# Type one-hots ahead of the source keys on VectorE, in the scatter stage of a graph network kernel

## The chip, the cores and the metric

The kernel runs on one core of one Trainium2 chip. The metric is the device time of one execution in microseconds (us). The engines of the core are TensorE (PE), VectorE (DVE), ScalarE (ACT), GpSimd (POOL) and SyncE (SP); each works through its own queue of instructions in order, and semaphores tie the queues together. A copy or a transfer that an engine issues runs on the DMA engines and reports its end on a semaphore.

## The reference

There are 6250 nodes with 256 features and 106,250 edges, sorted by destination. The first layer sends weighted half rows along the edges both ways and takes means; the second multiplies gathered rows with rows of a table of 500 relations.

```
row, col = src, dst
x_fwd = segment_sum(w * x[col, :128], row) / max(deg_row, 1)
x_bwd = segment_sum(w * x[row, 128:], col) / max(deg_col, 1)
x = layernorm(x + concat(x_fwd, x_bwd))
m = clifford_linear(x[src] * rel[edge_type], msg_w, msg_b) * sigmoid(rel[edge_type] @ gate_w.T + gate_b)
h = segment_sum(m * (deg_src[src] * deg_dst[dst]) ** -0.5, dst)
x = layernorm(x + clifford_linear(x + h, upd_w, upd_b))
```

## The kernel before

The edges are padded into 880 tiles of 128, so that a tile touches one block of 128 destination nodes. Four tiles are a group, and there are 220 groups. The kernel walks them three times. The walk of interest is the first, here the scatter stage: it computes `x_fwd`'s messages and writes them to DRAM (`rows_by_source`) in the order of their source, so that the next stage can sum them in runs. The second walk (gathering half rows of `x` by source, L606) and the third (gathering rows of the first layer's result, L625) follow.

In the scatter stage each engine has its own list for group n, and the order of work on each is the order of the code, with no scheduler:

- SP loads the edges' records (destination, source, weight, type), L465, four small transfers a group, and isn't held back by the other engines.
- DVE runs `forward`: `keys` of group n+1 (L1111 to L1126; the one that matters is L1118, the one-hot of the destination within its block, 128x512), then `positions` of group n (L1144 to L1149: where each row goes, `scatter_idx`), then for group n+1 `source_blocks` (L1131), `source_keys` (L1138: the source number written behind each row in `out_rows`) and `early_onehots` (L1155, four instructions: which relation type each edge of two tiles has).
- PE runs for group n: the counts behind the positions (L1552, L1557), the transposes of the next group's one-hot (`turn_onehots`, L1546, waits for L1118), the spread of its types (L1574), the products that pick the destination rows (`dst_rows`, L1594) and those that pick relation rows (`early_rows`, L1585, 24 matmuls, wait for L1155 of the same group).
- ACT copies between them (L719 the turned one-hot, L696 the types, which L1155 reads), weighs the rows into `out_rows` (`weigh_rows`, L728), keeps the relation rows (L703) and issues their store to DRAM (L706).
- POOL does nothing but issue the scatters: four indirect DMAs a group (L591), after `scatter_idx`, the keys and the weighed rows of the group are there.

`out_rows` has DEEP = 4 buffers. The key is written into the buffer of group n+1, which group n-3 used, so L1138 waits until the four scatters of group n-3 have landed:

```python
            def source_keys(k, m, peel=False):
                i, q = k * (DEEP // 2) + m // 2, m % 2
                if not peel:
                    dve.wait_ge(rows_stored[m], k * (16 * UNROLL))
```

The wait of `early_onehots` is for the copied types of its own group and for the relation rows of the group two before, whose one-hots had the same buffer.

Of the kernel before, what the change touches and what calls it, by code (L numbers as in the profile page):

```python
# [15 lines left out]
IN_FORWARD = (2, 2)  # L16
# [8 lines left out]
def build_gnn(nc, x, src, dst, edge_type, edge_weight, rel, msg_w, msg_b, upd_w, upd_b, gate_w, gate_b, out):  # L25
# [57 lines left out]
    with ExitStack() as ctx:  # L83
# [327 lines left out]
        def tiles(ap, n):  # L411
            return ap.rearrange("p (s c) -> p s c", s=n)
# [548 lines left out]
        def _(dve):  # L961
# [132 lines left out]
            def field(i, q, f):  # L1094
                return records[:, ds(i * (8 * UNROLL) + 4 * UNROLL * q, 4 * UNROLL)].rearrange(
                    "p (s f) -> p s f", f=4)[:, :, f]

            def bcast(ap, n=P):

                return ap.unsqueeze(2).broadcast_to([P, ap.shape[1], n])  # L1100

            def every(ap, n=UNROLL):

                return ap.unsqueeze(1).broadcast_to([P, n, ap.shape[1]])

            def keys(i, q):

                n = i * 2 + (q + 1)
                dve.wait_ge(rec_in, i * (32 * UNROLL) + 32 * UNROLL)
                local = field(i, q, 0)  # L1110
                dve.tensor_tensor(local, local, tile_base[:, ds(i * (2 * UNROLL) + q * UNROLL, UNROLL)],  # L1111
                                  ALU.subtract).then_inc(local_ready, 1)
                dve.wait_ge(local_ready, n)
                dve.tensor_scalar(not_neg[:, :], local, 0.0, None, ALU.is_ge).then_inc(not_neg_ready, 1)
                dve.wait_ge(src_int_ready, n)
                dve.tensor_scalar(src_block[:, :], src_int[q][:, :], P.bit_length() - 1, None,
                                  ALU.arith_shift_right).then_inc(src_block_ready, 1)
                dve.tensor_tensor(tiles(onehot[q][:, :], UNROLL), every(iota_free[:, :]), bcast(local),  # L1118
                                  ALU.is_equal).then_inc(onehot_ready, 1)
                dve.wait_ge(not_neg_ready, n)  # L1120
                dve.scalar_tensor_tensor(out=valid[q][:, :], in0=local, scalar=float(P), in1=not_neg[:, :],
                                         op0=ALU.is_lt, op1=ALU.mult).then_inc(valid_ready, 1)
                dve.wait_ge(src_block_ready, n)
                dve.wait_ge(valid_ready, n)

                dve.scalar_tensor_tensor(out=block_rel[:, :], in0=src_block[:, :], scalar=float(NB), in1=valid[q][:, :],  # L1126
                                         op0=ALU.subtract, op1=ALU.mult).then_inc(block_rel_ready, 1)

            def source_blocks(q, n):
                dve.wait_ge(block_rel_ready, n)  # L1130
                dve.tensor_tensor(tiles(block_onehot[q][:, :], UNROLL), every(iota_block[:, :]), bcast(block_rel[:, :], NBX),  # L1131
                                  ALU.is_equal).then_inc(block_onehot_ready, 1)
# [5 lines that stand above are left out]
                dve.scalar_tensor_tensor(out=tiles(out_rows[m], UNROLL)[:, :, H + 1], in0=field(i, q, 1), scalar=FAR,  # L1138
                                         in1=valid[q][:, :], op0=ALU.subtract, op1=ALU.mult).then_inc(key_ready, 1)

            def positions(m, n):
                q = m % 2
                dve.wait_ge(ranked, n)
                dve.tensor_tensor(ranked_sb[:, :], rank_bank[:, 0:UNROLL * NBX], block_onehot[q][:, :],  # L1144
                                  ALU.mult).then_inc(ranked_copied, 1)
                dve.wait_ge(ranked_copied, n)
                dve.tensor_reduce(position[:, :], tiles(ranked_sb[:, :], UNROLL), AX_X, ALU.add).then_inc(position_ready, 1)
                dve.wait_ge(position_ready, n)
                dve.tensor_copy(scatter_idx[m][:, :], position[:, :]).then_inc(scatter_idx_ready, 1)  # L1149

            def early_onehots(q, e, num):
                dve.wait_ge(early_copied, e + 1)
                dve.wait_ge(early_rows_done, e)
                for k in range(RK):
                    eq = dve.tensor_scalar(early_onehot[q][:, k * num * P:(k + 1) * num * P], types_early[0:RT, 0:num * P],  # L1155
                                           iota_type[0:RT, k:k + 1], None, ALU.is_equal)
                eq.then_inc(early_onehot_ready, 1)

            def forward(k, m, last=False, peel=False):
                n, q = k * DEEP + (m + 1), m % 2  # L1160
                following = not (last and m == DEEP - 1)
                if following:
                    keys(k * (DEEP // 2) + (m + 1) // 2, 1 - q)
                positions(m, n)
                if following:
                    source_blocks(1 - q, n + 1)
                    source_keys(k + (m + 1) // DEEP, (m + 1) % DEEP, peel=peel and m < DEEP - 1)
                    early_onehots(1 - q, n + 1, IN_FORWARD[1 - q])

            def run_lengths():  # L1170
                dve.wait_ge(src_counted, 1)
# [33 lines left out]
            early_onehots(0, 1, IN_FORWARD[0])  # L1205
            run_lengths()
            forward(0, 0, peel=True)
            run_selection()
            forward(0, 1, peel=True)
            run_tables()  # L1210
            for m in range(2, DEEP):
                forward(0, m, peel=True)
# [264 lines left out]
            last, q = BATCHES - 1, (BATCHES - 1) % 2  # L1477
# [354 lines left out]
```

## Time and profile before

| | us |
|---|---|
| median of 3 runs | 3667.71 |
| lowest and highest of them | 3663.22, 3668.36 |
| the profiled execution's own time | 3657.01 |
| its span, first to last instruction | 3655.2 |
| first scatter issued (L591) | 70.88 |
| last scatter issued | 1206.13 |

The profile is of one execution. Its times count from the first instruction of the span; the scatter stage is the stretch from about 70 to 1207 us, nearly a third of it.

### The profile page before, as it was taken

To read this page: it belongs to the slowest core of one execution; us is meant where nothing else is said; L and a number is where in the kernel's file an instruction comes from. 1 tells how busy PE (TensorE), PEld (TensorE's weight loads), DVE (VectorE), ACT (ScalarE), POOL (GpSimd) and SP (SyncE) were. 2 spreads that over 40 slices of the span, in tenths; PEclk is the share of its full clock that TensorE was granted. 3 is DMA by queue.
4 is the path that set the end of the run, shared out by engine and by line. 5 is a ranking of instruction groups with operands and counts; after the bars stand their busy time and mean duration, and the time that the engine had idled before them with its cause. 6 is when DMAs were issued, how large, how long until landed. Compare 5 with 4: busy or idle time off the path is not lost.

```text
span 3655.2 us, 96944 instructions
## 1 busy us (share of the span) xinstructions
PE 2880.0 (79%) x22380; PEld 2325.7 (64%) x22381; DVE 2636.7 (72%) x9263; ACT 1481.6 (41%) x5473; POOL 2585.7 (71%) x2666
## 2 busy tenths in 40 slices
PE   7989888999988677777777777558878777777776
PEld 4888877888877566666666666435555544444445
DVE  7666666666666566666666666788888888787788
ACT  3656655566656444444444444541111111111105
POOL 4777777777777777777777777347777777777770
PEclk9999999999999899999999999879999999999999
DMA  5333333333332455555555555356666666666662
GB/s 144 109 106 104 106 105 106 103 107 106 106 104 97 124 143 144 142 143 143 142 144 141 140 145 140 112 153 177 176 176 178 172 176 178 176 176 172 174 181 73
DMA packets 375749, 506.45 MB, mean 139 GB/s; under 512 B 186608, under 2 KB 234296, under 8 KB 375596
## 3 DMA queue, kind: packets, MB, share of 16 engines
q0 software_dynamic: 98736, 234.36, 23.5%
q1 hardware_dynamic: 207465, 178.27, 17.5%
q10 hardware_dynamic: 69520, 93.50, 7.2%
q8 instruction: 10, 0.16, 0.0%
q14 instruction: 18, 0.15, 0.0%
HBM read 345.52 MB, written 160.33 MB: 138 GB/s over the span
## 4 chain that ended last, share of the span: by engine, by line
issue 23%; DMA 21%; POOL 17%; SPq 17%; DVE 13%; PE 4%; DVEq 2%; ACT 1%; POOLq 0%; ACTq 0%
POOL ring L606 15%; DMA ring<-scaled_nodes,gather_idx 15%; SPq L465 9%; SPq L416 6%; DMA records<-edge_records 5%; DVE product L1389 4%; DVE acc L1403 2%; POOL rows_by_source L591 1%; DVE ring L1377 1%; DMA rows_by_source<-ring,scatter_idx 1%; DVE product L1394 1%; SPq L452 1%; PE bank L1585 1%; POOL ring L625 1%; DVE stats L1302 1%
## 5 line engine op out<-in xcount | busy, mean ns | idle before, releaser
L625 POOL DMA_INDIRECT ring<-scaled_nodes,gather_idx x880 | 858.3, 975 | 374.7 <-issue 363.1
L591 POOL DMA_INDIRECT rows_by_source<-ring,scatter_idx x880 | 866.6, 985 | 285.6 <-issue 186.9
L1585 PE MATMUL bank<-rel_parts,acc 125*128 125x258 bf16 x7920 | 961.3, 274 | 122.7 <-DVE acc L1155 121.5
L606 POOL DMA_INDIRECT ring<-in_x_dram,gather_idx x880 | 838.0, 952 | 286.0 <-issue 285.1
L1585 PEld LDWEIGHTS bank<-rel_parts,acc 125*128 125x128 bf16 x7920 | 756.1, 98 | 268.9 <-DVE acc L1155 162.8
L1760 PE MATMUL bank<-product,onehot_w 128*128 128x257 f32 x1760 | 503.7, 409 | 177.4 <-DVE product L1389 173.5
L1760 PEld LDWEIGHTS bank<-product,onehot_w 128*128 128x128 f32 x1760 | 293.3, 195 | 295.4 <-issue 199.2
L1727 PE MATMUL bank<-rel_parts,ring 125*128 125x257 bf16 x2640 | 380.7, 280 | 90.7 <-DVE ring L1377 90.7
L886 ACT CAST gather_idx<-records 128x4 int32 (+1 forms) x220 | 43.3, 197 | 973.9 <-DMA ring<-scaled_nodes,gather_idx 973.9
L1239 DVE TENSOR_TENSOR acc<-acc,bank 128x129 f32 x880 | 255.5, 290 | 243.8 <-PE bank L1648 156.6
L1403 DVE TENSOR_TENSOR acc<-acc,bank 128x257 f32 x880 | 368.7, 419 | 72.2 <-PE bank L1760 15.7
L1727 PEld LDWEIGHTS bank<-rel_parts,ring 125*128 125x128 bf16 x2640 | 246.3, 100 | 226.4 <-DVE ring L1377 163.0
L1155 DVE TENSOR_SCALAR acc<-types_early,iota_type 125x256 bf16<-125x256 bf16 (+1 forms) x1760 | 371.5, 291 | 7.2 <-ACT types_early L696 4.1
L703 ACT COPY product<-bank 128x258 f32<-128x258 f32 x660 | 225.4, 377 | 366.0 <-PE bank L1585 352.3
L798 ACT ACTIVATE ring<-ring,weight 128x128 f32<-128x128 f32 x880 | 281.3, 390 | 214.6 <-DMA ring<-in_x_dram,gather_idx 199.3
L1389 DVE TENSOR_TENSOR product<-ring 128x257 f32<-128x257 f32 x660 | 243.3, 424 | 141.7 <-DMA ring<-scaled_nodes,gather_idx 131.1
L1657 PE MATMUL bank<-ring,product 128*128 128x129 f32 x2200 | 300.7, 284 | 0.0
L728 ACT ACTIVATE ring<-bank,weight 128x128 f32<-128x128 f32 x880 | 252.2, 371 | 50.7 <-issue 29.5
L1138 DVE SCALAR_TENSOR_TENSOR ring<-records,valid 128x4 f32<-128x4 f32 x220 | 37.8, 172 | 325.0 <-DMA rows_by_source<-ring,scatter_idx 324.9
L1657 PEld LDWEIGHTS bank<-ring,product 128*128 128x128 f32 x2200 | 265.0, 192 | 3.7
L1648 PE MATMUL bank<-ring,onehot_w 128*128 128x129 f32 x1760 | 242.0, 280 | 25.8 <-ACT ring L798 24.9
L1594 PE MATMUL bank<-nodes,onehot_w 128*128 x1760 | 252.0, 286 | 0.0
(220 smaller groups left out, 4002.4 us busy)
## 6 DMA issues: line engine op xcount, KB each, us to landing
ring<-early_relation_rows SPq DMA_DIRECT2D x220, 387.0 KB
ring<-rows_by_source SPq DMA_DIRECT2D x220, 325.0 KB
early_relation_rows<-product ACTq DMA_DIRECT2D x220, 258.0 KB
early_relation_rows<-product ACTq DMA_DIRECT2D x220, 129.0 KB
records<-edge_records SPq DMA_DIRECT2D x880, 2.0 KB
rows_by_source<-ring,scatter_idx POOLq DMA_INDIRECT x880
ring<-in_x_dram,gather_idx POOLq DMA_INDIRECT x880
ring<-scaled_nodes,gather_idx POOLq DMA_INDIRECT x880
```

Of the source, the lines that this page charges most:

```text
L465: sp.dma_start(records[:, ds(i * (8 * UNROLL) + 4 * (q * UNROLL + s), 4)], rec_dram[ds(offsets[s], P), :]).then_inc(rec_in, 16)
L591: pool.indirect_dma_start(row_dram, bass.IndirectOffsetOnAxis(ap=scatter_idx[m][:, s:s + 1], axis=0), out_rows[m][:, s * W0:(s + 1) * W0], ...
L606: pool.indirect_dma_start(xg[q][:, s * H:(s + 1) * H], None, x_halves, bass.IndirectOffsetOnAxis(ap=gather_idx[q][:, s:s + 1], axis=0)).th ...
L625: pool.indirect_dma_start(hg[q][:, s * W1:(s + 1) * W1], None, h_dram, bass.IndirectOffsetOnAxis(ap=gather_idx[q][:, s:s + 1], axis=0)).th ...
L798: scaled = act.mul(xs[q][:, s * W0:s * W0 + H], xg[q][:, s * H:(s + 1) * H], weight[q][:, s:s + 1])
L1155: eq = dve.tensor_scalar(early_onehot[q][:, k * num * P:(k + 1) * num * P], types_early[0:RT, 0:num * P], iota_type[0:RT, k:k + 1], None, ...
L1389: dve.tensor_tensor(product[q][:, here], hg[q][:, here], rg[q][:, here], ALU.mult).then_inc(tile_product_ready, 1)
L1403: dve.tensor_tensor(here, here, bank[s % SUM_BANKS][:, 0:C + 1], ALU.add).then_inc(acc1_added, 1)
L1585: mm = pe.matmul(banks[t][:, 0:W1], early_onehot[q][:, c0:c0 + P], rel_part[part][:, k * W1:(k + 1) * W1], start=(part == 0 and k == 0), s ...
L1657: mm = pe.matmul(run_bank[q], run_onehot[q][:, j * P:(j + 1) * P], run_rows[q][:, j * W0:j * W0 + H + 1], start=(j == 0), stop=(j == RUN - 1))
L1727: mm = pe.matmul(row_bank[q][t][:, 0:C + 1], type_onehot[q][:, c0:c0 + P], rel_part[part][:, k * W1:k * W1 + C + 1], start=(part == 0 and ...
L1760: pe.matmul(bank[s % SUM_BANKS][:, 0:C + 1], onehot_w[q][:, s * P:(s + 1) * P], product[q][:, s * W1:s * W1 + C + 1], start=True, stop=Tru ...
```

## The change

The calls of `early_onehots` and `source_keys` in DVE's `forward` change places. No instruction is added or taken away, and the calls ahead of the first group stay as they were. All other engines have the same instructions in the same order.

```diff
                 positions(m, n)
                 if following:
                     source_blocks(1 - q, n + 1)
+                    early_onehots(1 - q, n + 1, IN_FORWARD[1 - q])
                     source_keys(k + (m + 1) // DEEP, (m + 1) % DEEP, peel=peel and m < DEEP - 1)
-                    early_onehots(1 - q, n + 1, IN_FORWARD[1 - q])
```

The first place is DVE's queue in the loop over the groups, where L1138 waits. Its rows before, from the block one-hot (L1131) of one group to the destination one-hot (L1118) of the next; ISA and REGISTER_ALU rows prepare waits and addresses:

```order
L1131 TENSOR_TENSOR block_onehot<-iota_block,block_rel 128x200
L1138 ISA
L1138 SCALAR_TENSOR_TENSOR ring<-records,valid 128x4
L1152 REGISTER_ALU
L1155 TENSOR_SCALAR acc<-types_early,iota_type 125x256 x4
L1111 ISA
L1111 TENSOR_TENSOR records<-records,tile_base 128x4
L1113 REGISTER_ALU
L1114 TENSOR_SCALAR not_neg<-records 128x4
L1116 TENSOR_SCALAR src_block<-src_int 128x4
L1118 TENSOR_TENSOR onehot<-iota_free,records 128x512
```

and the same stretch in the changed kernel:

```order
L1131 TENSOR_TENSOR block_onehot<-iota_block,block_rel 128x200
L1152 REGISTER_ALU
L1155 TENSOR_SCALAR acc<-types_early,iota_type 125x256 x4
L1138 ISA
L1138 SCALAR_TENSOR_TENSOR ring<-records,valid 128x4
L1111 ISA
L1111 TENSOR_TENSOR records<-records,tile_base 128x4
```

The four L1155 have moved from behind the waiting L1138 to ahead of it, and L1118 is now four instructions nearer to L1138.

The second place is DVE's queue in the first groups, written out ahead of the loop, where L1138 has nothing to wait for:

```order
 L1149 CAST scatter_idx<-position 128x4
 L1131 TENSOR_TENSOR block_onehot<-iota_block,block_rel 128x200
-L1138 SCALAR_TENSOR_TENSOR ring<-records,valid 128x4
-L1155 TENSOR_SCALAR acc<-types_early,iota_type 125x256 x4
+L1155 TENSOR_SCALAR acc<-types_early,iota_type 125x256 x4
+L1138 SCALAR_TENSOR_TENSOR ring<-records,valid 128x4
 L1179 COPY runs<-bank 50x2
```

Here the key of the next group comes behind the type one-hots and whatever they wait for.

## Rows read from the trace of the kernel before

**Rows 1.** Costliest groups: line, engine, operation | busy us, mean ns | idle before, releaser

```profile
L591 POOL DMA_INDIRECT rows_by_source<-ring,scatter_idx x880 | 866.6, 985 | 285.6 <-issue 186.9
L1138 DVE SCALAR_TENSOR_TENSOR ring<-records,valid 128x4 f32<-128x4 f32 x220 | 37.8, 172 | 325.0 <-DMA rows_by_source<-ring,scatter_idx 324.9
```

**Rows 2.** Busy us (x instructions) by stretch: PE, PEld, DVE, ACT, POOL; clock, DMA share, GB/s

```profile
600.00:800.00 200.00, 180.72 (x1799) 161.29 (x1797) 130.96 (x586) 120.38 (x433) 152.43 (x157) 1.00 0.36 105
```

**Rows 3.** Waits of POOL, 84 to 1207 us: us in total, times, longest

```profile
POOL rows_by_source L591 <- issue: 184.4, 605, 0.3
POOL rows_by_source L591 <- DVE scatter_idx L1149: 49.1, 161, 0.3
POOL rows_by_source L591 <- ACT ring L728: 33.0, 104, 1.6
```

**Rows 4.** Instructions by line, first and last start; the x488 and x496 up to 700 us

```profile
L591 POOL DMA_INDIRECT rows_by_source<-ring,scatter_idx x880: 963/968/1575, 70.9 to 1206.1; - x176
...
L591 POOL DMA_INDIRECT rows_by_source<-ring,scatter_idx x488: 963/968/1575, 70.9 to 699.8; - x163
...
L728 ACT ACTIVATE ring<-bank,weight x496: 360/368/401, 68.8 to 696.8; 128x128 f32<-128x128 f32 x166
```

**Rows 5.** Timeline of a group: start, length, engine, line [idle before, releaser]

```profile
699.80 0.97 POOL L591 DMA_INDIRECT rows_by_source<-ring,scatter_idx  x1 [0.30 <-issue]
...
702.66 0.17 DVE L1138 SCALAR_TENSOR_TENSOR ring<-records,valid 128x4 f32<-128x4 f32 x1 [1.49 <-DMA rows_by_source<-ring,scatter_idx]
...
702.85 0.95 DVE L1155 TENSOR_SCALAR acc<-types_early,iota_type 125x256 bf16<-125x256 bf16 x4
...
703.63 1.01 POOL L591 DMA_INDIRECT rows_by_source<-ring,scatter_idx  x1 [0.30 <-issue]
...
703.72 0.15 DVE L1111 TENSOR_TENSOR records<-records,tile_base  x1
...
704.06 0.68 DVE L1118 TENSOR_TENSOR onehot<-iota_free,records 128x512 bf16<-128x512 f32 x1
...
704.79 0.37 ACTq L706 DMA_DIRECT2D early_relation_rows<-product  x1
...
704.95 0.97 POOL L591 DMA_INDIRECT rows_by_source<-ring,scatter_idx  x1 [0.31 <-issue]
...
706.12 2.85 PE L1585 MATMUL bank<-rel_parts,acc 125*128 125x258 bf16 x24
```

**Rows 6.** Waits of PE, 200 to 1180 us

```profile
PE bank L1546 <- DVE onehot L1118: 99.3, 169, 1.6
```

**Rows 7.** POOL in one stretch: us, busy us (x instructions), clock, DMA share, GB/s

```profile
84.00:1207.00 1123.00, 857.46 (x872) 1.00 0.35 105
```

**Rows 8.** Timeline: L1118 and the scatter that starts just behind it

```profile
118.56 0.69 DVE L1118 TENSOR_TENSOR onehot<-iota_free,records 128x512 bf16<-128x512 f32 x1
118.86 1.22 POOL L591 DMA_INDIRECT rows_by_source<-ring,scatter_idx  x1 [0.30 <-issue]
...
337.82 0.68 DVE L1118 TENSOR_TENSOR onehot<-iota_free,records 128x512 bf16<-128x512 f32 x1
337.89 1.45 POOL L591 DMA_INDIRECT rows_by_source<-ring,scatter_idx  x1 [0.30 <-issue]
...
1168.68 0.69 DVE L1118 TENSOR_TENSOR onehot<-iota_free,records 128x512 bf16<-128x512 f32 x1
1168.75 1.46 POOL L591 DMA_INDIRECT rows_by_source<-ring,scatter_idx  x1 [0.30 <-issue]
```

**Rows 9.** Timeline: last scatter of a group, and the L1138 it releases

```profile
338.69 0.34 ACTq L706 DMA_DIRECT2D early_relation_rows<-product  x1
339.65 0.97 POOL L591 DMA_INDIRECT rows_by_source<-ring,scatter_idx  x1 [0.30 <-issue]
...
342.28 0.17 DVE L1138 SCALAR_TENSOR_TENSOR ring<-records,valid 128x4 f32<-128x4 f32 x1 [2.24 <-DMA rows_by_source<-ring,scatter_idx]
```

**Rows 10.** Timeline: an early group, in which L1138 doesn't wait

```profile
95.36 0.92 DVE L1155 TENSOR_SCALAR acc<-types_early,iota_type 125x256 bf16<-125x256 bf16 x4 [0.42 <-ACT types_early L696]
```

## Prediction

> **What bounds the kernel now.** I read the groups by cost first, because the change touches one wait. L1138 keeps VectorE idle for 325 us in all, 206 times, always until a scatter has landed [rows 1]. That looks like a large prize. The question is who pays for it, so the next view is the busy time by stretch. From 600 to 800 us POOL issues 157 scatters that are busy for 152.4 us [rows 2]; the waits say how long it was idle between them: never more than 0.3 us but for one wait of 1.6 us at the very start of the stage, whatever the releaser is called [rows 3]. The median scatter takes 0.968 us [rows 4], so one every 0.968 + 0.30 = 1.27 us is all that POOL can issue, and 157 x 1.27 = 199 of the 200 us are full. The 0.30 us is the same behind "issue" as behind a named engine; the names are those of the last semaphore event and no cause.
>
> The counts settle it. By 700 us POOL has started 488 scatters, that is 122 groups, while ScalarE has weighed 496 / 4 = 124 groups [rows 4]: the producers are two groups, 10 us, ahead. They would be further ahead if `out_rows` had more than four buffers. So L1138's wait is the back pressure of a full queue. TensorE is busy 181 of the 200 us [rows 2]; it waits for L1118 0.6 us a time, 99 us from 200 to 1180 us [rows 6], but it too is ahead of POOL and only passes the back pressure on. The other two walks over the edges come behind the last scatter, and nothing in them is changed.
>
> **What the floor of the stage is.** 4 x 1.27 = 5.07 us a group. From 84 to 1207 us POOL's 872 scatters are busy 857.5 us [rows 7]; at the median they would take 872 x 0.968 = 844.1. So 13.4 us is what the stage has above POOL's own pace; about 3 us more stand in the first four groups (the wait of 1.6 us, and a first scatter of 1.57 us). A change on VectorE can gain at most these 16 us, 0.4%, however much of the 325 us it removes.
>
> **The change, part by part.** Nothing is added or removed: 219 groups get the same instructions in another order. For each, 4 L1155 (0.87 us from 702.85 to the start of L1111 at 703.72 [rows 5]) move to ahead of the wait.
>
> (a) What is behind the wait starts earlier: L1111, L1118, then TensorE's transposes, and all that hangs on them, by 0.87 us relative to the landing of the scatter. Worth on the path: 0, since POOL has two groups in stock. VectorE's wait keeps its length: it has the same work a group in the same 5.1 us.
>
> (b) L1155 is earlier still; TensorE needed it at 706.12, 2.4 us after it was done [rows 5], so this was no wait either. Worth: 0.
>
> (c) L1138 now stands behind L1155 and its wait for the copied types. Where L1138 doesn't wait, up to about 120 us, L1155 waits 0.42 us and takes 0.9 [rows 10], so the key comes 1.3 us later. Queued behind it are the next group's L1111 to L1118, which have the same work ahead of them as before, and POOL, which asks for this key together with the weighed rows. TensorE makes those behind the transposes of the next L1118, and that still stands behind L1138 in the queue, so the key is there first. Worth: 0; if that cover were gone, 1.3 us once, since the stock of two groups hides it later.
>
> (d) The place of L1118 against POOL's starts. This is the only term that I find with a size. Where a scatter starts shortly behind the start of L1118, it is held: 0.07 us behind, it takes 1.45 or 1.46 us in place of 0.968, 0.30 us behind, 1.22 [rows 8]; 0.89 us behind, 0.97 [rows 5]. Over 190 groups between 200 and 1180 us I find 17 at 0.05 to 0.10 us with 0.49 us each (the first at 337.89, the last at 1168.75), four between 0.25 and 0.45 with 0.30 to 0.11, four at 0.50 with 0.06, and nothing beyond. So a scatter that starts d behind L1118 loses 0.57 - d. That is 8.3 us for the seventeen and 9.9 us by this law for all. L1155 holds scatters much less: 0.04 us more at 703.63 [rows 5], 2.3 us in all for 62 such starts.
>
> Where is L1118 after the change? The landing releases L1138; let the last scatter of that group start at 0. L1138 starts at 2.86 in the shown group, 2.63 in another [rows 5, 9]; over the 206 waits from 2.39 to 3.47, mean 2.75. It is 2.79 for the 173 of them while SP still loads records (to 1014 us) and 2.51 after that. POOL's next starts lie at 1.27, 2.54, 3.81 and 5.08. L1118 stood 1.40 behind L1138 [rows 5] (mean 1.37) and will stand 1.40 - 0.87, so 0.54 behind it. Before, only the quickest landings hit (2.40 + 1.37 = 3.77, just ahead of 3.81), most of them in the last 170 us. They are gone: 8 us gained. But now L1118 starts at 3.24 to 3.8 for the landings of 2.7 to 3.2, in the 0.57 us ahead of 3.81: with the same 206 landings 96 scatters are held by 0.21 us on average, 20 us. It would be +10 us net.
>
> Against this, the store of the relation rows (L706) also moves ahead by 0.87 us. It is issued 0.16 us before the last scatter of the group now [rows 5], and shares the DMA engines with it. In the seven groups before 1014 us where it came 0.8 us or more ahead (the first is in [rows 9]; the last landed at 897.6), the landings average 2.60 in place of 2.79. With landings shorter by 0.1 the law gives 12 us, by 0.2 it gives 8. I take 10 for L1118 and 2 to 4 us for L1155 (now 2.3), so +2 us net. Bounds: landings 0.3 shorter 4.4 us, net -5.5; unchanged, net +10; longer by 0.1, 27 us, net +17.
>
> The sum: the profiled execution's 3657.0 us would be 3659; the median of the runs stands 10.7 us above that one execution, and is what the forecast is counted from: 3667.7 + 2 = 3670 us.
>
> **The rivals.** (1) The collisions grow so far that it shows. The mechanism is (d), without the relief from the store: 20 us instead of 10, so about 3678 us, 3685 at the bound. It decides from 15 more scatters held for the full 0.49 us, or 35 held for 0.21. For it: the whole distribution of landings from 2.7 to 3.2, which is the middle of it, falls into the window. Against: the seven groups. The Trainium skill, "SBUF — State Buffer", section "SBUF: two separate sides", speaks for this rival: VectorE and GpSimd share a pair of ports, and a VectorE instruction with two SBUF inputs or in a two-port mode locks GpSimd, which writes the descriptors of its own DMAs, out for its whole length. By that rule L1118, with two SBUF inputs, holds as the rows show; L1155 would hold as hard, which the 0.04 us doesn't bear out.
>
> (2) TensorE and VectorE set the pace after all. Then the loop from a landing to L1118, to the transposes, the weighing and the scatter would be 0.87 us shorter every four groups: 206 / 4 x 0.87 = 45 us, of which POOL's own pace leaves 16; 3652 us. For it: TensorE's waits for L1118. Against: the stock of two groups, and that no POOL wait exceeds 0.3 us.
>
> (3) The collisions vanish, because landings are 0.3 us shorter or L1118 comes down in a gap: -5.5 to -10 us, 3658 to 3662.
>
> (4) VectorE blocks itself: L1155 waits for its types longer than the L1138 wait it hides behind. It would need ScalarE's copy 1.5 us later, the usual length of L1138's wait, and then 10 us more for POOL to run dry. From there each further 1 us costs 1 us a group, 206 us in all, 3870 us; the 0.42 us of [rows 10] is the longest such wait that I find, so it has next to no chance.
>
> **How the numbers follow.** Forecast, L1118's hits about as costly as before, net -7 to +7: 0.60. Rival 1: 0.27. Rivals 2 and 3 beyond -7 us: 0.11 together. Rival 4: 0.02. A measurement of this kernel tells about 0.2%, 7.3 us, from no change. That gives faster 0.11, same 0.60, slower 0.29. The range reaches from the middle of rival 3, 3659, to the bound of rival 1, 3685.
>
> **What would show it.** POOL's idle time stays 0.30 us a scatter, the stage's last scatter starts at 1206 plus or minus 10 us, L1138's waits stay about 325 us in 206, and L1118 starts 0.54 us behind L1138. The mean of L591 moves from 985 ns by at most 15 ns, with many excesses of 0.1 to 0.4 us where there were few of 0.49, and none after 1014 us. I am wrong if POOL's time between scatters shrinks below 0.30 us, if a stage other than this one moves, or if the excess over 0.968 us goes beyond 30 us, which would mean that delays reproduce themselves from group to group.

## The result, and the profile after

The changed kernel takes 3676.39 us (median of 6 runs, 3670.17 to 3684.8) against 3666.3 us for the kernel before (6 runs, 3663.22 to 3668.36): ratio 1.0032, 95% interval 1.0022 to 1.0043. It is slower by 10.1 us by the medians and by 12 us by the ratio. That lies inside the range, but it is rival 1 that happened and not the forecast. On another chip the same pair later gave 1.0046 (1.0032 to 1.0059).

The groups by cost for the scatters of the changed kernel, as the first row of [rows 1]:

```profile
L591 POOL DMA_INDIRECT rows_by_source<-ring,scatter_idx x880 | 880.1, 1000 | 286.8 <-issue 238.4
```

The 880 scatters are busy 880.1 us where they were 866.6: 13.5 us more, 1000 ns each instead of 985. Their idle time is the same. The span of the profiled execution rose from 3655.2 to 3668.3 us, by 13.1 us: the whole loss is inside the scatters themselves. POOL's waits from 84 to 1220 us, as [rows 3], the columns being us in total, times and the longest:

```profile
POOL rows_by_source L591 <- issue: 236.6, 776, 0.3
POOL rows_by_source L591 <- DVE scatter_idx L1149: 26.2, 86, 0.3
POOL rows_by_source L591 <- ACT ring L728: 4.6, 9, 2.2
```

Again 0.3 us at most, but for a wait of 2.2 us in the first groups. POOL is never starved. The instructions by line, scatters and weighed rows up to 700 us, as [rows 4]:

```profile
L591 POOL DMA_INDIRECT rows_by_source<-ring,scatter_idx x481: 963/968/1482, 70.8 to 699.6; - x161
...
L728 ACT ACTIVATE ring<-bank,weight x492: 360/368/402, 68.7 to 699.3; 128x128 f32<-128x128 f32 x164
```

POOL is seven scatters behind where it was (488), and ScalarE has 492 / 4 = 123 groups ready for POOL's 120: the stock is still there, a little larger. POOL in one stretch, as [rows 7]:

```profile
84.00:1220.00 1136.00, 870.76 (x871) 1.00 0.34 103
```

871 scatters at the median of 0.968 us would take 843.1; 27.6 us stand above it, where there were 13.4. Where they come from is seen in VectorE's and POOL's timeline of two groups, as [rows 5]:

```profile
704.66 0.97 POOL L591 DMA_INDIRECT rows_by_source<-ring,scatter_idx  x1 [0.30 <-issue]
...
705.86 0.17 DVE L1138 SCALAR_TENSOR_TENSOR ring<-records,valid 128x4 f32<-128x4 f32 x1 [1.23 <-DMA rows_by_source<-ring,scatter_idx]
705.93 0.96 POOL L591 DMA_INDIRECT rows_by_source<-ring,scatter_idx  x1 [0.30 <-issue]
...
706.61 0.17 DVE L1111 TENSOR_TENSOR records<-records,tile_base  x1 [0.59 <-issue]
...
706.97 0.68 DVE L1118 TENSOR_TENSOR onehot<-iota_free,records 128x512 bf16<-128x512 f32 x1
...
707.20 1.29 POOL L591 DMA_INDIRECT rows_by_source<-ring,scatter_idx  x1 [0.30 <-issue]
...
711.40 0.17 DVE L1138 SCALAR_TENSOR_TENSOR ring<-records,valid 128x4 f32<-128x4 f32 x1 [1.36 <-DMA rows_by_source<-ring,scatter_idx]
711.70 0.17 DVE L1111 TENSOR_TENSOR records<-records,tile_base  x1
...
712.05 0.68 DVE L1118 TENSOR_TENSOR onehot<-iota_free,records 128x512 bf16<-128x512 f32 x1
712.62 0.97 POOL L591 DMA_INDIRECT rows_by_source<-ring,scatter_idx  x1 [0.31 <-issue]
```

In the second group L1118 is 0.65 us behind L1138 and the next scatter starts 0.57 us after it, just out of reach: 0.97 us. In the first, VectorE stands idle 0.59 us between L1138 and L1111 with "issue" as the reason: it waited for nothing that the profile shows. L1118 comes 1.11 us behind L1138, the next scatter starts 0.23 us after it and takes 1.29 us.

Read over all groups from 200 to 1010 us, L1118 stands 0.64, 0.54, 0.74 and 1.10 us behind L1138, by the place of the group in the round of four, where it stood 1.35 to 1.39 in all places before. The 1.10 is always the group at the turn of VectorE's loop. From 200 to 1180 us, 45 of the 47 groups there have a scatter held, for 16.9 us; the other three places have 19 held in 141 groups, for 2.7 us. I take the turn for the main cause and test it below.

### The profile page after: what moved, and what is told of

It reads as the page before. It is cut to its first block and busy times, and to the rows that moved or that the text cites. A ratio compares the mean times of both kernels' runs of the same rounds, so it can differ in the third digit from the quotient of the medians.

```text
span 3668.3 us, 96944 instructions
## 1 busy us (share of the span) xinstructions
PE 2871.8 (78%) x22380; PEld 2321.0 (63%) x22381; DVE 2644.8 (72%) x9263; ACT 1482.2 (40%) x5473; POOL 2599.2 (71%) x2666
## 5 line engine op out<-in xcount | busy, mean ns | idle before, releaser
L591 POOL DMA_INDIRECT rows_by_source<-ring,scatter_idx x880 | 880.1, 1000 | 286.8 <-issue 238.4
L1155 DVE TENSOR_SCALAR acc<-types_early,iota_type 125x256 bf16<-125x256 bf16 (+1 forms) x1760 | 375.7, 296 | 9.3 <-ACT types_early L696 8.0
L728 ACT ACTIVATE ring<-bank,weight 128x128 f32<-128x128 f32 x880 | 252.0, 370 | 55.7 <-issue 32.6
L1648 PEld LDWEIGHTS bank<-ring,onehot_w 128*128 128x128 f32 x1760 | 214.8, 192 | 49.3 <-issue 43.8
```

Of the source, the lines that this page charges most:

```text
L591: pool.indirect_dma_start(row_dram, bass.IndirectOffsetOnAxis(ap=scatter_idx[m][:, s:s + 1], axis=0), out_rows[m][:, s * W0:(s + 1) * W0], ...
L1648: mm = pe.matmul(sum_bank[q][s], onehot_w[q][:, s * P:(s + 1) * P], xs[q][:, s * W0:s * W0 + H + 1], start=True, stop=True)
```

## The experiments

The measure beside the ratio is the scatters' busy time in each profiled execution, less 880 x 0.968 = 851.8 us: the hold. It is 14.8 us before and 28.3 us in the changed kernel. It is one execution's number: a second trace of the changed kernel, on another chip, has 32.7 us (run f1_changed below).

**The swap for three groups of four.** The group at the loop's turn keeps the old order:

```diff
-                    early_onehots(1 - q, n + 1, IN_FORWARD[1 - q])
+                    if m < DEEP - 1:
+                        early_onehots(1 - q, n + 1, IN_FORWARD[1 - q])
                     source_keys(k + (m + 1) // DEEP, (m + 1) % DEEP, peel=peel and m < DEEP - 1)
+                    if not (m < DEEP - 1):
+                        early_onehots(1 - q, n + 1, IN_FORWARD[1 - q])
```

> The change is made for three of four groups; for the group in front of the end of VectorE's loop (m = 3) the old order stays. In the trace of the changed kernel L1118 starts 0.54 to 0.74 us behind L1138 in three groups of four and 1.10 us in the one where the loop turns, and that one carries 16.9 of the 19.6 us that L1118 holds scatters. Theory 1 (the place of L1118 against the scatters' starts decides, and the loop's turn is what L1155 used to cover): the turn is covered again, L1118 costs 3 to 6 us, the sum over 0.968 us a scatter from 84 us on falls from 28 to 10 or 15, and the kernel is 12 us faster than the changed one and 0 to 6 us faster than the one before, ratio 0.998 to 1.000. Rival (type one-hots ahead of the key cost time in every group, by the longer way of the key or by L1155's own hold on the ports): three quarters of the loss stay, ratio 1.0024.

Measured: ratio 0.9992 (0.9981 to 1.0004), the time of the kernel before. The groups by cost, scatters:

```profile
L591 POOL DMA_INDIRECT rows_by_source<-ring,scatter_idx x880 | 870.5, 989 | 296.9 <-issue 223.8 <-ACT ring L728 45.1 <-DVE scatter_idx L1149 27.7
```

The hold is 18.7 us, 9.6 less than with the full swap; from 84 us on it is 17.7, above the 10 to 15 expected. At the turn L1118 is back at 1.42 us and holds nothing, in 48 groups; the other places hold 6.9 us. Three quarters of the swap cost next to nothing, so it is not the swap as such that costs.

**The swap only at the turn.** The same diff with `m == DEEP - 1`.

> The change is made only for the group in front of the end of the loop (m = 3). Theory 1 (the loop's turn, uncovered, puts L1118 just ahead of a scatter's start): most of the loss is here, L1118 holds scatters for 12 to 20 us in that quarter of the groups, ratio 1.002 to 1.005. Rival (each group pays alike): a quarter of the loss, ratio 1.0008.

Measured: ratio 1.0042 (1.0024 to 1.0061), as slow as the full swap. Rival "each group pays alike" is out. But the expected size was wrong: L1118 holds scatters for 36 us in the trace (11 to 12 were found at the turn, the rest in the groups of the old order). Two groups of its timeline show one of those:

```profile
706.21 0.17 DVE L1138 SCALAR_TENSOR_TENSOR ring<-records,valid 128x4 f32<-128x4 f32 x1 [1.44 <-DMA rows_by_source<-ring,scatter_idx]
...
707.52 0.68 DVE L1118 TENSOR_TENSOR onehot<-iota_free,records 128x512 bf16<-128x512 f32 x1
707.58 1.47 POOL L591 DMA_INDIRECT rows_by_source<-ring,scatter_idx  x1 [0.30 <-issue]
```

L1118 comes 1.31 us behind L1138, and a scatter starts 0.06 us after it. That is the collision of [rows 8], and here 54 scatters after 84 us last over 1.4 us where the kernel before had 17. From 200 to 1180 us, L1118 holds a scatter in 43 of the 140 groups that keep the old order, for 20.8 us, where the kernel before had 20 of 142 at these places, for 8.6. L1118 stands 1.35 us behind L1138 in them as before; what has moved is L1138, which starts a mean 2.63 us behind the scatter it waits for, where it was 2.75, and 2.63 + 1.35 is nearer to the window that ends at 3.81. What makes those landings shorter this trace doesn't show.

**L1118 without its second input in SBUF.** The one-hot of the destinations as four instructions that take the destination as a scalar per partition, in the old order (first) and in the new (second):

```diff
-                dve.tensor_tensor(tiles(onehot[q][:, :], UNROLL), every(iota_free[:, :]), bcast(local),
-                                  ALU.is_equal).then_inc(onehot_ready, 1)
+                for s in range(UNROLL):
+                    eq = dve.tensor_scalar(onehot[q][:, s * P:(s + 1) * P], iota_free[:, :], local[:, s:s + 1], None,
+                                           ALU.is_equal)
+                eq.then_inc(onehot_ready, 1)
```

> Order as before; L1118, one tensor_tensor of 128x512 with two inputs in SBUF, becomes four tensor_scalar of 128x128 that take the local destination as a scalar. Theory 1 (L1118 holds a scatter that starts within 0.57 us behind it, because it holds a port for its whole length): no scatter of 1.2 to 1.5 us is left, the 8 to 10 us are gone, ratio 0.997 to 0.9985. Rival (the long scatters come from the DMA rings or from something else at that time, L1118 only stands beside it): 17 or so scatters of 1.45 us stay, ratio 1.000.

> The changed kernel with the same four tensor_scalar in place of L1118. Theory 1: the order no longer matters, the 20 us that L1118 cost are gone and the kernel equals the one with the split and the old order within 4 us, ratio 0.997 to 0.999 to the kernel before. Rival (L1155 ahead of the key costs by itself): it stays 8 to 12 us behind the one with the old order.

Measured: 0.9965 (0.9953 to 0.9977) in the old order and 0.9968 (0.9956 to 0.9979) in the new, on one chip. The order of L1155 and L1138 makes no difference any more, and both beat the kernel before. The timeline of the old order with the split, where L1119 is the four instructions:

```profile
702.56 0.17 DVE L1140 SCALAR_TENSOR_TENSOR ring<-records,valid 128x4 f32<-128x4 f32 x1 [2.03 <-DMA rows_by_source<-ring,scatter_idx]
...
703.96 0.86 DVE L1119 TENSOR_SCALAR onehot<-iota_free,records 128x128 bf16<-128x128 f32 x4
704.22 1.05 POOL L591 DMA_INDIRECT rows_by_source<-ring,scatter_idx  x1 [0.30 <-issue]
```

A scatter that starts 0.26 us into them takes 1.05 us; behind L1118 at that distance it took about 0.3 us more than its 0.97. VectorE needs 0.86 us in place of 0.68 for it, and that costs nothing. The hold is 10.4 us in the old order (busy 862.2) and 9.3 in the new (861.1), and after 84 us no scatter lasts over 1.17 us in either. This is the decisive run for the change: the same data at the same place, another form of instruction, and the whole loss of the change is gone. By the medians both are also below the kernel before, by 11.1 and 9.7 us on this chip, and the first by 5.5 us on another. The traces show 4.4 and 5.5 us of that in the hold (14.8 against 10.4 and 9.3); where the rest is they don't show.

What it is in L1118 that holds a scatter, this pair leaves open, because the split does two things at once: it takes away the second input, and it cuts 0.68 us into pieces of 0.28 us. The run that would part them, four tensor_tensor of 128x128, was not made. The traces speak for the length. In a held scatter, its distance behind the start of the VectorE instruction and its extra time add up to 0.56 us for L1118 (0.68 us long), to 0.23 or 0.24 for L1131 (two inputs as well, 0.36 us long), and to 0.15 for one piece of L1155 or of the split L1118 (one input, 0.28 us long). In all three the hold ends 0.12 or 0.13 us before the instruction does. One held by L1131, from the changed kernel:

```profile
238.86 0.36 DVE L1131 TENSOR_TENSOR block_onehot<-iota_block,block_rel 128x200 bf16<-128x200 f32 x1
238.89 1.17 POOL L591 DMA_INDIRECT rows_by_source<-ring,scatter_idx  x1 [0.31 <-issue]
```

One thing speaks for the second input: 19 scatters of the split kernel in the old order start 0.06 to 0.08 us behind the first of the four pieces and aren't held, where L1118 before the split held all 17 that started at 0.05 to 0.10.

**Less work for TensorE.** On the split kernel in the old order, `early_rows` of the scatter stage sums one of its three parts:

```diff
-                early_rows(row_bank_forward, q, n, IN_FORWARD[q])
+                early_rows(row_bank_forward, q, n, IN_FORWARD[q], parts=1)
```

> The split kernel in the old order (L1118 as four tensor_scalar), with only 8 of the 24 relation matmuls of a group in the scatter stage; this leaves two of the three bf16 parts of the relation rows of two tiles a group out of the output. TensorE's work falls from 4.6 to about 2.8 us a group. Theory 1 (POOL's issue of 1.27 us a scatter sets the pace): time within 4 us of the split kernel, ratio 0.9955 to 0.9975, last scatter at the same time. Rival (TensorE and VectorE set the pace through the loop over the four buffers): the stage shortens by more than 10 us, ratio below 0.994.

Measured: 0.9975 (0.9966 to 0.9983). The stretch from 600 to 800 us, columns as in [rows 2], and the scatters by line:

```profile
600.00:800.00 200.00, 140.94 (x1177) 121.63 (x1175) 140.18 (x704) 118.97 (x430) 152.43 (x157) 0.82 0.36 105
```

```profile
L591 POOL DMA_INDIRECT rows_by_source<-ring,scatter_idx x880: 963/967/1127, 72.5 to 1198.3; - x176
```

TensorE has a third fewer matmuls, and POOL issues the same 157 scatters in 200 us as in [rows 2]. From the first to the last scatter it is 1125.8 us, 5.4 less than the 1131.2 of the split kernel (75.8 to 1207.0), of which 4.3 are its shorter scatters (busy 857.9 against 862.2). The rival's ratio was below 0.994. POOL's own issue is the pace, as the argument of the prediction had it.

**L1118 later by four small instructions.** On the changed kernel, behind L1138:

```diff
+                    for j in range(4):
+                        dve.memset(filler[:, j * UNROLL:(j + 1) * UNROLL], 0.0)
```

> The changed kernel with four memsets of 128x4 behind L1138, so that L1118 comes about 0.3 us later, 0.84 to 1.04 us behind L1138 in three groups of four and 1.4 in the fourth. The law 0.57 minus the distance, laid over the changed kernel's own landings, gives 36 us for L1118's hold on scatters against 23 for that kernel. Theory 1: some 13 us above the changed kernel, ratio 1.005 to 1.008. Rival (four small operations in an engine with over 1 us of idle time a group cost nothing): ratio 1.003, as the changed kernel.

Measured: 1.0064 (1.0051 to 1.0077). That is the ratio that the law gave, and it is above the changed kernel's 1.0032 and 1.0046; but those are of two other chips, and the interval of the second (1.0032 to 1.0059) overlaps with this one. The profiled execution doesn't bear out 13 us more: its hold is 32.6 us, against 28.3 and 32.7 in the two traces of the changed kernel. So it isn't shown that the memsets cost time in sum.

What the trace does show is that the hold moves with the place of L1118. From 200 to 1180 us, L1118 stands 0.76 us behind L1138 in the three places inside the loop and holds scatters there for 17.6 us, where the two traces of the changed kernel have 2.7 and 11.2. At the turn it stands 1.22 us behind, partly past the window, and holds for 7.3 us, where they have 16.9 and 13.7.

**The loop turned half as often.**

```diff
-            with dve.Fori(1, ROUNDS - 1) as k:
-                for m in range(DEEP):
-                    forward(k, m)
+            for m in range(DEEP):
+                forward(1, m)
+            with dve.Fori(0, (ROUNDS - 3) // 2) as pair:
+                for half in range(2):
+                    for m in range(DEEP):
+                        forward(pair * 2 + (2 + half), m)
```

> The changed kernel with two rounds of four groups in each turn of VectorE's loop, so that the loop turns every eight groups. Theory 1 (it is the loop's turn behind L1138 that puts L1118 1.10 us behind it): the late L1118 comes in one group of eight, and half of its 17 us go, 6 to 10 us below the changed kernel, ratio 1.000 to 1.002. Rival (the first group of a round waits for something else, such as ScalarE's source numbers or the records): nothing changes against the changed kernel, ratio 1.003.

Measured: 1.0030 (1.0019 to 1.0041). By the ratio alone this went the rival's way. The profile did not: L1118 is now late (1.24 us behind L1138) only in one group of eight and 0.70 behind it in the middle of the doubled body, and it holds scatters for 12.6 us from 200 to 1180 us in place of 19.6. The changed kernel was not run on that chip, so I ran the pair once more, side by side.

> The changed kernel once more, so that it stands beside the next three on one chip. Every theory: ratio 1.002 to 1.0045.

> VectorE's loop turns every eight groups instead of four, order as in the changed kernel; its first run, beside other kernels, gave 1.0030, where theory 1 had expected 1.000 to 1.002, but its trace has 12.6 us of hold by L1118 against 19.6. Theory 1 with the turn as the cause: 5 to 10 us below the changed kernel on the same chip. Rival (the turn is no cause): within 3 us of it.

Measured on one chip: the changed kernel 3677.84 us, ratio 1.0046 (1.0032 to 1.0059); with two rounds a turn 3668.89 us, 1.0025 (1.0016 to 1.0034). The difference is 8.9 us, as the turn's theory had it; the first comparison had been across chips. The scatters by cost, in the changed kernel and then with two rounds a turn:

```profile
L591 POOL DMA_INDIRECT rows_by_source<-ring,scatter_idx x880 | 884.5, 1005 | 287.2 <-issue 243.7 <-ACT ring L728 25.6 <-DVE scatter_idx L1149 18.0
```

```profile
L591 POOL DMA_INDIRECT rows_by_source<-ring,scatter_idx x880 | 876.5, 996 | 287.0 <-issue 240.0 <-ACT ring L728 26.5 <-DVE scatter_idx L1149 20.4
```

884.5 - 876.5 = 8.0 us of the 8.9 are in the scatters' own length.

The second trace of the changed kernel differs from the first in one thing that matters. L1118 stands at the same distances behind L1138, but L1138 itself starts a mean 2.68 us behind the scatter it waits for, up to 1014 us, where the first trace has 2.56. From 200 to 1180 us L1118 holds scatters for 24.9 us: 13.7 at the turn (34 of 47 groups) and 11.2 in the other three places (61 of 140), where the first trace had 16.9 and 2.7. With two rounds a turn it holds for 14.6 us. So the turn is the largest part in both traces, but in this one the three other places carry nearly half.

**Both one-hots split.** The old order, L1118 as above and L1131 likewise as four instructions of 128x50, against the split of L1118 alone:

```diff
-                dve.tensor_tensor(tiles(block_onehot[q][:, :], UNROLL), every(iota_block[:, :]), bcast(block_rel[:, :], NBX),
-                                  ALU.is_equal).then_inc(block_onehot_ready, 1)
+                for s in range(UNROLL):
+                    eq = dve.tensor_scalar(block_onehot[q][:, s * NBX:(s + 1) * NBX], iota_block[:, :], block_rel[:, s:s + 1],
+                                           None, ALU.is_equal)
+                eq.then_inc(block_onehot_ready, 1)
```

> The split kernel in the old order, with L1131 (128x200, two inputs in SBUF) also as four tensor_scalar of 128x50. Theory 1 (a VectorE operation with two SBUF inputs holds scatters, those with one hold them by less than 0.1 us): the 11 us that POOL still stands above 0.968 us a scatter fall to 5 to 8 us, ratio 0.995 to 0.997. Rival (each further instruction start costs as much as it saves): no gain over the split of L1118 alone, ratio 0.9965 or above.

> L1118 as four tensor_scalar in the old order, as before: ratio 0.9955 to 0.998.

> L1118 and L1131 as four tensor_scalar each. The trace of the first run has 7 us above 0.968 us a scatter against 11 us for the split of L1118 alone. Theory 1: 2 to 5 us faster than that one on the same chip. Rival (its first ratio, 0.9981, shows that the second split gives back what it saves): no faster.

Measured: both split 0.9981 (0.9972 to 0.9989) on a first chip; then, on the chip of the last pair, 3649.66 us and 0.9971 (0.9961 to 0.9982) against 3653.77 us and 0.9981 (0.9971 to 0.9991) for the split of L1118 alone. The second split gives 4 us, with intervals that overlap; both of its ratios are above the 0.995 to 0.997 expected. Its scatters:

```profile
L591 POOL DMA_INDIRECT rows_by_source<-ring,scatter_idx x880 | 857.7, 975 | 288.3 <-issue 237.0 <-DVE scatter_idx L1153 28.0 <-ACT ring L728 23.2
```

The hold is down to 5.9 us, from 10.1 in the split of L1118 alone on that chip. This version is the fastest found: 0.3% faster than the kernel before and 28 us faster than the changed one on the same chip.

## Why the prediction was right and where it failed

**The bound.** Right. POOL's idle time stayed 0.3 us a scatter, the gains of (a) and (b) were 0 (TensorE needed L1155 2.3 us after its end by [rows 5], not 2.4), and a third less work for TensorE changed nothing. L1138's idle time did not stay at 325 us; it fell, as the kernel's trace by line has it:

```profile
L1138 DVE SCALAR_TENSOR_TENSOR ring<-records,valid x220: 149/167/239, 62.9 to 1203.9; 128x4 f32<-128x4 f32 x110
...
  DMA rows_by_source<-ring,scatter_idx: 281.1, 204
```

44 us of it are gone and nobody gained them: 0.2 us a group went into the new idle time in front of L1111, a wait that changed its place. (c) Right within 1 us: the longest wait in the first groups rose from 1.6 to 2.2 us, once.

**The one term with a size, (d).** The mechanism, L1118 holding scatters that start behind it, was right. The landings did get shorter: before 1014 us L1138 starts a mean 2.56 us behind the scatter it waits for, and 2.68 in the second trace, where it was 2.79 and I had expected 0.1 to 0.2 less. The store of the relation rows, named as the reason, is issued 1.4 and 1.25 us (medians) ahead of the last scatter of the group instead of 0.3, but no run moved the store alone. With L1118 at 0.54 us behind L1138 the law would then give 2 us in the first trace and 12 in the second.

What failed is the step "L1118 stood 1.40 behind L1138 and will stand 1.40 - 0.87, so 0.54 behind it". It subtracted busy time and took what is left for a constant. L1118 stands at 0.54 in one place of four, and at 0.64, 0.74 and, at the loop's turn, 1.10 in the others. In the old order the register work for the next group, and the loop's branch, come while the four L1155 run, and VectorE has no idle time in front of L1111 in any group; with L1155 ahead of the wait this work stands bare between L1138 and L1111, as 0.58 us of idle time (median) at the turn and 0.02 to 0.22 at the other places. With the old order at the turn alone (run e1_swap_three) it is 0 there again. L1118's share of the hold is 21.8 us from 84 us on, and 28.6 in the second trace, where I had taken 10 (10.3 before). The rest of the term was off too: L1131, which has two inputs in SBUF as well and which I had left out, went from 1.0 to 5.9 us, and L1155 from 2.8 to 0.3 where I had 2 to 4. In sum about +14 where I had written +2.

Of the signs under "what would show it", four failed besides the length of L1138's waits. L1118's distance is one. The last scatter starts at 1220.6 us, and at 1225.8 in the second trace, outside 1206 plus or minus 10. "None after 1014 us" fails by a scatter of 1.29 us at 1167.7. And a sign of being wrong was an excess over 30 us: it is 28.3 us in the first trace and 32.7 in the second, where the mean of L591 is up by 20 ns and not at most 15. No run tests whether delays reproduce themselves from group to group.

**Rival 1** came true at 12 us. It was priced for landings as long as before; they were shorter, and the turn and the other late places made up for it. That the result lies in the range is due to the range having been drawn out to this rival's bound. Rivals 2 and 4 are excluded by POOL's waits. Rival 3 shows up only with the split, where L1118 as one long instruction is gone: 5.5 to 11 us below the kernel before.

**L1155, and the rule of the Trainium skill.** The prediction took the 0.04 us at 703.63 for a sign that L1155 holds less hard than L1118. It holds as hard for its length: that scatter starts in the last of the four pieces, late in its 0.28 us, and every held scatter behind such a piece fits the same sum, a hold that ends 0.12 or 0.13 us before the instruction does. By the rule that the prediction quotes from the Trainium skill, "SBUF — State Buffer", section "SBUF: two separate sides", an instruction with two SBUF inputs or in a two-port mode locks GpSimd out for its whole length. The traces agree for L1118 and L1131, but for those last 0.12 us; in which mode the pieces with one input run, no trace shows.

What stays open: whether the second input or the length of L1118 is what costs; what sets the length of the landings, which differ between two traces of the same kernel (2.56 and 2.68 us) and move the hold by several us; and how much of the difference between chips (1.0032 and 1.0046; 0.9965 and 0.9981) is this.

## What to carry to other kernels

A wait that ends on a full queue's back pressure was worth nothing here, however long it was: count how far the producers are ahead before pricing it. In a stage that GpSimd's DMA issue sets, as this one, look at which long VectorE instructions start just ahead of an issue. Here a one-hot written as four short instructions, with the compared value as a scalar, cost 0.18 us more of VectorE and took the long holds away. And when an instruction is moved out of the shadow of a long one, what its engine prepares behind it (loop turns, addresses) comes into the open: its distance to a neighbour wasn't the old one less the moved instruction.

## What the runs showed of the hardware

- A 128x512 tensor_tensor with both inputs in SBUF (0.68 us) delayed a GpSimd indirect DMA of 0.97 us that started 0.05 to 0.10 us behind it by 0.49 us, and one at 0.30 us by 0.26; beyond 0.57 us, nothing. Eleven that started 0.04 us ahead of it took 0.97 us, undelayed (kernel before).
- In held scatters, distance plus delay is 0.56 us for that instruction, 0.23 or 0.24 us for a 128x200 tensor_tensor (0.36 us long) and 0.15 us for a tensor_scalar of 125x256 or 128x128 (0.28 us long).
- The turn of VectorE's loop cost 0.4 to 0.6 us more idle time than the other places when nothing was running ahead of it, and 0 behind four instructions of 0.87 us together.
- The instruction that waits for an indirect scatter of 128 rows starts 2.4 to 3.5 us after the scatter's issue starts. In the changed kernel, where a 258 KB store is issued about 1 us earlier relative to it, the mean before 1014 us is 0.23 us shorter in one trace and 0.11 us in another; the store isn't shown to be the reason.
- With a third fewer matmuls in the stage TensorE's mean granted clock from 600 to 800 us was 0.82 where it had been 1.00, without an effect on the time.
